# A two-graph GNN and mixture-of-experts kernel: the row work between the attends as one pass, with weights folded in the first stage

## The edit

`layernorm`, `combine`, `project`, `narrow` and `fetch_back` are removed, and one function, `sweep`, takes their place in six calls. It goes over the rows in units of two tiles (products) and batches of eight tiles (statistics), in one block. VectorE divides the sums or cleans the fetched rows, adds them into `X`, takes the statistics, and normalizes into `acc` (`dve_norm=True` in every sweep that has a layer norm); TensorE transposes straight from `acc`, and hT, stage and stores have three buffers instead of two. Bias and relu of the first GAT layer are applied by ScalarE where it evicts the transposes. The weights of the four layers are loaded and folded in `prepare` and stay in SBUF; the zeros for `slot_rows` are written during the first sweep and no longer in `prepare`. The second attend's `Beside` no longer stores its product as a base: VectorE adds the bias and the scaled product to `X` inside the attend.

```diff
-        prepare(c, a, K, X, acc, e1, slot_rows)
-        layernorm(c, "n1_", X, H)
-        project(c, "a1_", K, H, a["L0_gnn_fc1_wT"], a["L0_gnn_fc1_w"], a["attn_a1"], 8,
-                table8, keep=turned_x)
+        prepare(c, a, K, X, acc, e1)
+        sweep(c, "a1_", K, acc, X, layer=0, table=table8, keep=turned_x, clear=slot_rows, dve_norm=True)
...
-        combine(c, "c1_", K, acc, 8, H, a["L0_gnn_bias1"], (base_a,), relu=True, degree=True)
-        project(c, "a2_", K, H, a["L0_gnn_fc2_wT"], a["L0_gnn_fc2_w"], a["attn_a2"], 1,
-                table1, keep=turned_h)
+        sweep(c, "a2_", K, acc, sums=8, degree=True, base=base_a, relu=True, bias=K.bias1, layer=1, table=table1, keep=turned_h)
...
-               Beside(K, "s2_", (turned_x, turned_h), (a["w_base"][:, D:2 * D], a["w_base2"]), a["b_base"][:, D:2 * D], base_b))
-        combine(c, "c2_", K, acc, 1, X, a["L0_gnn_bias2"], (base_b,), residual=True)
+               Beside(K, "s2_", (turned_x, turned_h), (a["w_base"][:, D:2 * D], a["w_base2"]), a["b_base"][:, D:2 * D],
+                      onto=X, more=a["L0_gnn_bias2"]))
         c.renew()
-        layernorm(c, "n2_", X, H)
...
-            narrow(c, "r1_", K, H, a["L0_ffn_gate_w"], lg)
+            sweep(c, "r1_", K, acc, X, sums=1, weights=a["L0_ffn_gate_w"], out=lg, dve_norm=True)
...
-        fetch_back(c, K, slot_out, X)
         c.renew()
-        layernorm(c, "n3_", X, H)
-        project(c, "b1_", K, H, a["L1_gnn_W1T"], a["L1_gnn_W1"], a["attn_c1"], 4, table4)
+        sweep(c, "b1_", K, acc, X, slot_out=slot_out, layer=2, table=table4, dve_norm=True)
...
-        combine(c, "c3_", K, acc, 4, H, relu=True)
-        project(c, "b2_", K, H, a["L1_gnn_W2T"], a["L1_gnn_W2"], a["attn_c2"], 1, table1)
+        sweep(c, "b2_", K, acc, sums=4, relu=True, layer=3, table=table1)
...
-        combine(c, "c4_", K, acc, 1, X, residual=True)
...
-        layernorm(c, "n4_", X, H)
...
-        narrow(c, "r2_", K, H, a["L1_ffn_W_gat"], hg[:, :, 0:16])
+        sweep(c, "r2_", K, acc, X, sums=1, weights=a["L1_ffn_W_gat"], out=hg[:, :, 0:16], dve_norm=True)
```

The order of VectorE's work in a sweep, the helpers it calls, and ScalarE's order beside it:

```diff
+                def divide(u):
+                    ts = span_of(u, UNIT)
+                    n = ts.stop - ts.start
+                    r = acc[:, ts, 0:D].rearrange("p t (h f) -> p t h f", h=sums)
+                    ins = v.tensor_tensor(r, r, rs[:, ts, :].unsqueeze(3).to_broadcast([P, n, sums, D // sums]), ALU.mult)
...
+                def with_base(u):
+                    v.wait_ge(s_load[u % LOADS], (u // LOADS + 1) * 16)
+                    v.wait_ge(*divided[u])
+                    for j, t in enumerate(tiles_of(u, UNIT)):
+                        v.scalar_tensor_tensor(row(acc, t), ld[:, u % LOADS, j], K.norm[:, t:t + 1], row(acc, t), ALU.mult, ALU.add).then_inc(s_rows, 1)
+
+                def fetched(b):
...
+                    v.wait_ge(s_share, ts.stop)
...
+                    st(v.tensor_scalar(zb, got, FMAX, 10000.0, ALU.is_gt, ALU.mult))
+                    st(v.tensor_scalar(lb, got, -FMAX, 10000.0, ALU.is_lt, ALU.mult))
+                    st(v.tensor_scalar(fb, got, 0.0, 0.0, ALU.mult, ALU.is_equal))
+                    st.wait()
+                    st(v.tensor_tensor(zb, zb, lb, ALU.subtract))
+                    c.hold(v, *st.point())
+                    st(v.copy_predicated(zb, fb, got))
+                    st.wait()
+                    st(v.tensor_tensor(rows, rows, zb, ALU.add))
...
+                def divided_sums(b):
+                    for t in tiles_of(b, BATCH):
+                        st(v.scalar_tensor_tensor(row(X, t), row(acc, t), rs[:, t, 0:1], row(X, t), ALU.mult, ALU.add))
...
+                def variance(b):
+                    for t in tiles_of(b, BATCH):
...
+                        st(v.bn_stats(stats[:, t, :], row(X, t)))
+                    st.wait()
...
+                def scales(b):
+                    ts = span_of(b, BATCH)
+                    v.wait_ge(s_std, b + 1)
+                    st(v.reciprocal(rstd[:, ts], rstd[:, ts]))
+                    st.wait()
+                    v.scalar_tensor_tensor(shift[:, ts], total[:, ts], -0.5, rstd[:, ts], ALU.mult, ALU.mult).then_inc(s_scale, 1)
+                    if dve_norm:
+                        v.wait_ge(s_scale, b + 1)
+                        for t in tiles_of(b, BATCH):
+                            v.tensor_scalar(row(acc, t), row(X, t), rstd[:, t:t + 1], shift[:, t:t + 1], ALU.mult, ALU.add).then_inc(s_rows, 1)
+
+                if X is None:
+                    divide(0)
+                    for u in range(UNITS):
+                        if u + 1 < UNITS:
+                            divide(u + 1)
+                        if base is not None:
+                            with_base(u)
+                else:
+                    for b in range(BATCHES + 1):
+                        if b < BATCHES:
+                            if fetch:
+                                fetched(b)
+                            elif sums:
+                                divided_sums(b)
+                        if b:
+                            scales(b - 1)
+                        if b < BATCHES:
+                            variance(b)
...
+                    for b in range(BATCHES + 1):
+                        if fetch and b + 1 < BATCHES:
+                            shared(b + 1)
+                        before = [u for u in range((b - 1) * PARTS, b * PARTS) if 0 <= u < UNITS]
+                        for u in before[0:2]:
+                            unit(u)
+                        if b < BATCHES:
+                            rooted(b)
+                        for u in before[2:3]:
+                            unit(u)
...
+                        for u in before[3:4]:
+                            unit(u)
```

In `Beside`, when it adds onto `X`:

```diff
     def vector_rows(self, v, i, r):
...
+        x = self.onto[:, at(j), :].rearrange("p a f -> p (a f)")
+        v.tensor_tensor(x, x, self.brow[:], ALU.add).then_inc(self.s_first, 1)
 
     def vector_results(self, v, i, r):
...
+        v.wait_ge(self.s_first, j + 1)
+        v.wait_ge(self.s_mm, j + 1)
+        x = self.onto[:, at(j), :].rearrange("p a f -> p (a f)")
+        v.scalar_tensor_tensor(x, self.ps[:, 0:D], self.K.norm[:, at(j)], x, ALU.mult, ALU.add).then_inc(self.s_out, 1)
```

More of the change, by code:

```diff
@@ L408, in prepare @@
         ps_sum, ps_pre = c.ps("ps_sum", [P, 512], ctx), c.ps("ps_pre", [P, 512], ctx)
+        ps_fold = c.ps("ps_fold", [P, 512], ctx)
+        NL = len(LAYERS)
+        wn, attn = sb("wn", [P, NL, 2, D]), sb("attn", [P, NL, 2, 2])
+        parted = [l for l in range(NL) if LAYERS[l][3] > 1]
+        most = max(LAYERS[l][3] for l in range(NL))
+        off_i, off, own_head = sb("off_i", [P, len(parted), 2, most], I32), sb("off", [P, len(parted), 2, most]), sb("own_head", [P, len(parted), 2, most])
+        fold = sb("fold", [P, len(parted), 2, 2, most])
+        folded = lambda l: ps_fold[:, 32 * l:32 * l + 4 * LAYERS[l][3]].rearrange("p (k n) -> p k n", k=2)
         with nc.Block() as block:
@@ L424, in _ @@
                                    pattern=[[1, P]], channel_multiplier=-1).then_inc(s_const, 1)
+                for n, l in enumerate(parted):
+                    heads = LAYERS[l][3]
+                    pool.iota(off_i[:, n, :, 0:heads], [[P, 2], [-(D // heads), heads]], base=0, channel_multiplier=1).then_inc(s_side, 1)
                 pool.wait_ge(s_flag, 1)
@@ L500, in _ @@
                     act.activation(junk2, dst_f[:], ACT.Sign, bias=K.above[:, t:t + 1], accum_out=cnt[:, t:t + 1]).then_inc(s_act, 1)
+                act.wait_ge(s_folded, 1)
+                for l in range(NL):
+                    act.copy(K.layers[l][1][:, :, D:D + 2 * LAYERS[l][3]], folded(l)).then_inc(s_whole, 1)
             @block.tensor
@@ L756, in _, with tiles_of, span_of, sweep @@
                     do(v.scalar_tensor_tensor(m, m, 0.2, m, ALU.mult, ALU.max))
-def project(c, name, K, h, w_t, w_nat, attn_dram, heads, table, keep=None):
+UNIT, BATCH = 2, 8
+UNITS, BATCHES = -(-T // UNIT), -(-T // BATCH)
+FMAX = float(np.finfo(np.float32).max)
+def tiles_of(n, size):
+    return range(n * size, min(T, (n + 1) * size))
+def span_of(n, size):
+    ts = tiles_of(n, size)
+    return slice(ts.start, ts.stop)
+def sweep(c, name, K, acc, X=None, sums=0, degree=False, base=None, relu=False, bias=None, slot_out=None,
+          layer=None, table=None, keep=None, weights=None, out=None, clear=None, dve_norm=False):
@@ L773, in project @@
-    nf = D + 2 * heads
+    s_dve, s_rows, s_hT, s_hTc, s_mm, s_out, s_w = (sem(x) for x in ("dve", "rows", "hT", "hTc", "mm", "out", "w"))
+    s_var, s_std, s_scale, s_aux, s_max = (sem(x) for x in ("var", "std", "scale", "aux", "max"))
+    BUFS, LOADS, GOT = 3, 6, 3
+    s_store, s_keep = [sem(f"store{i}") for i in range(BUFS)], [sem(f"keep{i}") for i in range(BUFS)]
+    s_load = [sem(f"load{i}") for i in range(LOADS)] if base is not None else []
+    s_share, s_clear = sem("share"), sem("clear")
```

(185 more changed lines are left out.)

419 lines of the change are left out of this document (124 added, 295 removed).

## The computation

```python
# x: 6250 x 256, 100000 edges sorted by dst
h  = layernorm(x)                               # L0 gnn
feat = h @ fc1_w.T                              # 8 heads
h0 = segment_sum(feat[src] * a, dst) + bias1    # a = softmax over the edges of dst
h1 = relu(h0 + norm * (h @ wb0.T + bb0))        # norm = 1 / degree
h2 = gat(h1, fc2_w, heads=1) + bias2
x  = x + h2 + norm * (concat(h, h1) @ wb1.T + bb1)
x  = x + nan_to_num(top1_experts(layernorm(x))) # L0 ffn, 8 experts, a capacity each
h  = relu(gat(layernorm(x), W1, heads=4))       # L1 gnn
x  = x + gat(h, W2, heads=1)
x  = x + top2_experts(layernorm(x), gates)      # L1 ffn; gates from a GAT on 131072 edges
```

## The kernel as it stood

| | before |
|---|---|
| median of 3 runs | 7349.58 us |
| profiled execution, its own time | 7346.66 us |
| its span in the profile | 7344.9 us |
| mean granted TensorE clock | 0.793 |
| PE busy | 5513.8 us (75%) |
| DVE busy | 4472.9 us (61%) |
| ACT busy | 2368.3 us (32%) |
| POOL busy | 4314.1 us (59%) |

### One profiled run, no edit

One profiled execution on the slowest core, in us unless ns is written; L12 is line 12 of the kernel. 1 busy time (PEld: TensorE's weight loads), 2 busy tenths in 40 slices (PEclk: granted clock), 3 DMA queues, 4 the chain that ended last, 5 costly groups with the idle time before them and its releaser, 6 DMA issues. The chain is left out here.

```text
span 7344.9 us, 113305 instructions
## 1 busy us (share of the span) xinstructions
PE 5513.8 (75%) x24830; PEld 4333.2 (59%) x24831; DVE 4472.9 (61%) x10800; ACT 2368.3 (32%) x7955; POOL 4314.1 (59%) x4558
## 2 busy tenths in 40 slices
PE   3677877588888349945788887787886399999993
PEld 2555665466666236634666665555554377777773
DVE  4677777556556726734777775555656355555557
ACT  3444443323233113323444443322222133223320
POOL 0677775277777220032777772777775177777772
PEclk9788887788888659976766777777777599999995
DMA  4555554455555222212554452455553122222247
GB/s 167 139 147 148 148 147 128 148 152 151 152 151 152 83 76 69 69 53 81 133 133 133 132 133 87 131 133 131 132 133 93 44 52 59 54 54 54 57 54 188
DMA packets 477113, 822.47 MB, mean 112 GB/s; under 512 B 101198, under 2 KB 290501, under 8 KB 475376
## 3 DMA queue, kind: packets, MB, share of 16 engines
q0 software_dynamic: 200032, 468.97, 27.7%
q1 hardware_dynamic: 227888, 305.57, 13.1%
q10 hardware_dynamic: 49008, 46.02, 1.9%
HBM read 711.47 MB, written 109.96 MB: 112 GB/s over the span
## 5 line engine op out<-in xcount | busy, mean ns | idle before, releaser
L985 POOL DMA_INDIRECT g_ring<-table,g_idx x3328 | 3145.6, 945 | 1042.3 <-issue 983.6
L1071 PE MATMUL g_po<-g_ring,g_M 128*128 128x257 f32 (+3 forms) x8832 | 2600.8, 449 | 556.7 <-DVE g_ring L1149 353.6
L1071 PEld LDWEIGHTS g_po<-g_ring,g_M 128*128 128x128 f32 x8832 | 1800.6, 236 | 1181.0 <-DVE acc L1104 453.7
L1104 DVE TENSOR_TENSOR acc<-acc,g_po 128x257 f32 (+2 forms) x3328 | 1401.5, 421 | 553.1 <-PE g_po L1071 373.3
L985 POOL DMA_INDIRECT g_ring<-tab_s,g_idx x1088 | 1026.6, 944 | 352.6 <-issue 325.8
L1043 PEld LDWEIGHTS g_pe<-er,g_MT 128*128 128x128 f32 x6720 | 959.7, 224 | 388.3 <-issue 361.0
L1043 PE MATMUL g_pe<-er,g_MT 128*128 x6720 | 942.3, 276 | 278.5 <-DVE g_z L1131 214.4
L1127 DVE TENSOR_TENSOR g_z<-g_ring,g_pe 128x32 f32<-128x32 f32 (+2 forms) x552 | 101.8, 184 | 1113.0 <-DMA g_ring<-table,g_idx 766.8
L1021 ACT ACTIVATE g_ring<-g_ring 128x32 f32<-128x32 f32 (+1 forms) x3328 | 773.0, 321 | 6.7
L1111 DVE TENSOR_TENSOR g_MT<-g_row,g_pc 128x512 f32<-128x512 bf16 (+1 forms) x986 | 743.1, 755 | 11.4 <-DMA g_row<-e1locals 5.8
L1086 DVE TENSOR_TENSOR g_M<-g_pc,e1dst_cols 128x512 f32<-128x512 f32 x848 | 581.1, 686 | 5.7 <-ACT g_pc L997 5.7
(11 more groups left out here) (373 smaller groups left out, 4979.1 us busy)
## 6 DMA issues: line engine op xcount, KB each, us to landing
g_row<-e1locals SPq DMA_DIRECT2D x424, 256.0 KB, 3.6
g_ring<-table,g_idx POOLq DMA_INDIRECT x3328, 2.8
g_row<-e2locals SPq DMA_DIRECT2D x138, 256.0 KB
y_dram<-v_ys SPq DMA_DIRECT2D x64, 384.0 KB
g_ring<-tab_s,g_idx POOLq DMA_INDIRECT x1088, 2.4
m_y<-y_dram ACTq DMA_DIRECT2D x16, 896.0 KB, 12.1
s_hT<-turned_x ACTq DMA_DIRECT2D x94, 128.0 KB
m_y<-y_dram SPq DMA_DIRECT2D x12, 896.0 KB, 11.0
```

The source lines that it names most:

```text
L985: pool.indirect_dma_start(out=ring[:, r, k, 0:width], out_offset=None, in_=table, in_offset=bass.IndirectOffsetOnAxis(ap=idx[:, r, k:k + 1 ...
L1071: pe.matmul(ps_o[k][:, 0:nr], M[:, r % MB, k, :], ring[:, r, k, 0:nr], start=True, stop=True).then_inc(s_main, 1)
L1104: v.tensor_tensor(a, a, ps_o[k][:, 0:nr], ALU.add).then_inc(s_add, 1)
```

## On the chip

New time over old: 0.9504, so faster.

The changed kernel takes 6983.44 us, the median of four runs (6978.57 to 6996.39), against 7349.01 us for the kernel before, a ratio of 0.9504 (95% interval 0.9487 to 0.9520). That is 366 us less; the prediction said 6995 us, 355 less. The profiled execution of the changed kernel is the slowest of its four, 13 us above the median.

A forecast was written before the change was run, and what follows sets the result against it. The prediction took the six stages between the attends to run DVE and PE in series; pipelining saves 363 us (891 to 528), less 8 us allowed for the second attend, giving 6995 us, range 6935 to 7065.

The forecast's parts named there:

- The main cause, overlap: Between the attends, one pipelined pass replaces halves run in series: six stages take 528 us instead of 891, 363 less.
- the two engines' busy times nearly add up to each stage: In each of six stages between the attends, PE and DVE work in series instead of overlapping, 891 us in all.
- The rule for a stage, longer half plus start and tail: Each merged stage costs the longer of PE's and DVE's halves plus a start and a tail, 528 us for six.
- The first stage, 78 us, with its zero-filling "now beside its stores": The first pass over the rows is bound by PE and takes 78 us instead of 124, zeros written beside its stores.
- The small operations, 18 us in seven batches: In DVE's half of stages with a layer norm, small operations and ACT's root take an estimated 18 us.
- The third and sixth stage, 80 us: These two passes over the rows take 80 us each, instead of 167 and 130.
- The second attend, 8 us allowed for two more VectorE operations per tile: Two operations on each of 49 tiles add about 40 us of DVE busy time, mostly hidden; 8 us allowed.
- The way it could have ended slower: DVE's 40 us delay the second attend and semaphore waits at every two-tile unit cancel the savings: about 7390 us, chance 0.02.

## Afterwards

### Why the prediction was right, and where some of its terms were wrong

The six stages are the passes over the rows between the attends and experts, numbered in the order in which they run; VectorE's half of a stage is sums, statistics and normalizing, TensorE's half transposes and products.

**The main cause, overlap: right.** The kernel became 366 us faster because the stages between the attends, which ran VectorE's half and TensorE's half one after the other, now run them together: 891 us became 528. With the same work and only TensorE's start held back until VectorE had done all rows (the roots and the loads of the base went ahead of it), the stages took 754 us and the kernel 7219 us instead of 6983. So 226 us of the 363 are overlap. The other 137 us are the remainder. They are put down to the work that has gone, without a run for it: row copies, separate passes for bias, base and residual, and starts with a load and fold of weights. VectorE's busy time in the six stages fell by nearly as much, from 470 us to 335; 39 us of it went into the second attend. The prediction's reading that the two engines' busy times nearly add up to each stage held for five of six; in the fourth they were 176 of 226 us, and VectorE was idle 47 of its first 111 us, in which the gathers ran.

**The rule for a stage, longer half plus start and tail: right within 7 us in five of the six.** With it the prediction said 78, 75, 80, 148, 67 and 80 us; measured were 104, 72, 75, 141, 61 and 75. Both lists add up to 528, but that is luck: one stage was 26 us too short in the forecast and five together 26 us too long.

**The first stage, 78 us, with its zero-filling "now beside its stores": wrong, it took 104.** The prediction took two costs as hidden that weren't.
- It gave no time to the fold of four layers' weights in the first block. VectorE had waited 12.2 us at that block's end before, for the stores of the zeros (8 MB at about 430 GB/s, until about 46 us). Moving the zeros away took that wait off, and the fold put a longer one in its place: VectorE now waits 15.7 us, of which the 64 matmuls on TensorE, 42.5 to 56.3 us, are nearly all. With them done during the counts, the statistics began at 44.6 us instead of 58.7.
- It took the zeros as free beside the stores. They are issued by ScalarE ahead of its first square root, which VectorE needs to normalize its first rows: the issues took 18.1 us, and VectorE stood 16.1 us for that root. Issued by SyncE between the stores, the wait was gone and the pass 7.5 us shorter, not 16: the DMA engines then ran at about 345 GB/s most of the time, and ScalarE waited 14.8 us for stores. So the zeros cost issue time and, by these waits, bandwidth.
- Both edits together made the kernel 22.7 us faster (6972.12 against 6994.85 us, timed side by side), most of the 26 us missed. With them the first stage took 82 us, close to the 78 forecast.

The Trainium skill, in "DMA: Bandwidth & Descriptors", section "Issuing engines are not separate DMA queues", says that issuing from several engines saves only sequencer time, "usually small relative to the DMA itself". Here it was 18.1 us for 8 MB, about 75% of the 24 us that 8 MB take at 345 GB/s; the same eight transfers, spaced out, took 0.55 us each to issue. In the kernel before, eight of the same size in packets of 8 KB instead of 1 KB took 7.85 us.

**The small operations, 18 us in seven batches: mis-sized, they are about 7.** The 18 us were an estimate with no row behind it. A batch of the third stage takes VectorE 9.66 us, and about 1 us of that is statistics' arithmetic and reciprocals. So VectorE's half is 60 us there, not 68 or more. Of the fourth stage's VectorE half the prediction's terms made 122 us (114 less 10 plus 18), and 108 were measured. With 19 us until the first gathered batch is there and 14 us of waits and tail, that made 141 us instead of 148.

**The third and sixth stage, 80 us: near, but TensorE sets them.** By the prediction's terms VectorE's half, some 68 us, was the longer one. In the third stage TensorE gets its first rows 13 us in and then works without a gap: it is busy 59.98 of the last 61 us at a granted clock of 0.50, the lower of its two levels, 1.2 GHz. With 16 us of VectorE's work moved to ScalarE the stage kept its 75 us. The first pass had 1.00, also in the 19 us (60 to 79) in which TensorE did nothing. The Trainium skill, "TensorE: Matmul & The Clock Gate", section "What's actually happening", names just two states of the gate, 4/8 and 8/8 of a 2.4 GHz clock. The stretches here agree, with 0.50 and 1.00; a value between them, as the fourth stage's 0.72, is a mean over a window. What kept the third and sixth stage at the lower level was not tested.

**The second attend, 8 us allowed for two more VectorE operations per tile: right to within its uncertainty.** Inside 1040 us of it VectorE is busy 656 us instead of 617, the 39 us that were forecast as about 40, and the attend takes 1061 us instead of 1058. The first and third attend, whose code did not change, took 2 us more as well. So nothing can be charged to the operations that clearly exceeds that drift; they were not taken out in a run.

**The way it could have ended slower** was that VectorE's 40 us delayed the second attend and that the engines, waiting for one another at each unit, gained nothing from the pass. Neither happened: in the third stage TensorE waited about 1 us in all for rows once it had the first.

**Left open.** How the 137 us that are not overlap divide among copies, passes and folds was not measured apart. What follows the sixth stage took 11 us longer in the first profile of the changed kernel than before. Its code is the same in all seven profiles from the change on, and from the sixth stage's last product on they show 1563 to 1574 us, so much of the 11 us can be scatter; no run sought the reason.

### What to carry to other kernels

Where busy times of two engines add up to a stage's span, the stage is a series, and one pass over its tiles can win up to the shorter of the two halves (here 226 us, where the shorter halves of the six stages, in the kernel without overlap, add up to 283); both can be read from windows beforehand. Price next what the merged pass puts ahead of its first tile: here a fold that ended a block late and eight DMA issues in front of a root of eight columns cost 23 us, which no busy time showed. Look also at how a transfer is cut when it moves: the zeros went from packets of 8 KB to packets of 1 KB. Moving work from the busier engine pays only if that engine ends the stage: normalizing on ScalarE instead of VectorE freed VectorE about 16 us per pass and made the kernel slower, by 35 us against the changed kernel's first median and 23 against its second.

### What the runs showed of the hardware

- A DMA issue is not of constant cost. Of eight 1 MB transfers issued in a row by ScalarE the shortest issue took 0.64 us and the median one 2.84 us; issued by SyncE one every third unit they took 0.55 us. These were packets of 1 KB, moved at about 345 GB/s; from the fourth on the issuing engine stood at each issue about as long as 1 MB takes at that rate, and its compute behind it.
- Eight transfers of 1 MB in packets of 8 KB, in the kernel before, moved at 414 to 438 GB/s and took 7.85 us to issue in all, against 18.1 us for the eight in packets of 1 KB. The source differed too (one block of zeros 8 KB long in each partition, against 1 KB read eight times), and no run parted the two.
- In the third stage TensorE was busy 59.98 of 61 us, right after a stretch in which it did nothing, and was granted 0.50 of its clock throughout. Being busy without a gap was not enough for the higher level there. In the first stage the granted clock was 1.00 from 60 to 79 us, in which it did nothing at all.
- Medians of different sessions differ by as much as a small edit: the kernel before took 7349.65 us in one and 7356.77 us in another, and the changed one 6983.44 and 6994.85 us. Single runs of one kernel in one session lay up to 18 us apart. An edit of 14 us was visible in the trace and not in medians of different sessions.
